# Layer norm one step earlier in the attention of 32 query heads

## What was changed

VectorE computes the moments two steps ahead of the turn and the normalized rows one step ahead; before, that was one step ahead and the same step. GpSimd's small operation for each tile moves along by one step. TensorE's and ScalarE's lists stay as they are, and so do the buffers.

```diff
@@ GpSimd
-            for t in turns[0]:
+            for t in turns[0] + turns[1]:
                 norm(t)
             for s in range(B):
...
-                for t in turns.get(s + 1, ()):
+                for t in turns.get(s + 2, ()):
                     norm(t)
@@ VectorE
             for t in turns.get(0, ()):
                 moments(t)
+                normalized(t)
+            for t in turns.get(1, ()):
+                moments(t)
             for s in range(STEPS2):
                 if s < B:
                     shift(s)
...
                     heads_low((s - 4) // 2)
-                for t in turns.get(s, ()):
+                for t in turns.get(s + 1, ()):
                     normalized(t)
                 if s < B:
                     total(s)
-                for t in turns.get(s + 1, ()):
+                for t in turns.get(s + 2, ()):
                     moments(t)
```

## What the kernel has to compute

```python
Q = query @ Wq + bq          # query = layernorm(x)
K = key @ Wk + bk            # key = value = ctx
V = value @ Wv + bv
scores = jnp.einsum('bhgqd,bhkd->bhgqk', Q, K) * scale
w = jax.nn.softmax(scores, axis=-1)
y = jnp.einsum('bhgqk,bhkd->bhgqd', w, V)
y = y.transpose(0, 3, 1, 2, 4).reshape(B, S, EMBED)
x = x + jnp.tanh(g_xattn[2]) * (y @ Wo + bo)
```

## Where the time went without the edit

| what | measured |
| --- | --- |
| median of three executions | 2685.19 us |
| the profiled execution | 2685.12 us, its span 2683.4 us |
| TensorE matmul busy, whole span | 2303.4 us, 86% |
| VectorE busy, whole span | 1895.1 us, 71% |
| from 1377 us to 1590 us of the span: waits of the turning matmuls for normalized rows | 19.7 us in 11 waits |
| granted TensorE clock, 1350 to 1400, 1400 to 1450, 1450 to 1500 us | 0.70, 0.93, 1.00 |
| VectorE, one operation: maximum of scores, subtraction | 1.22 us, 1.23 us |
| VectorE: low half of a turned tile; normalized rows | 0.68 us; 0.54 us |
| VectorE: moments of one tile, from the start of the statistics to the end of the last | about 1.05 us |
| VectorE: sum of exponents and reciprocal | 1.47 us |

### One profiled run, no edit

One profiled execution on the slowest core, in us unless ns is written; L12 is line 12 of the kernel. 1 busy time (PEld: TensorE's weight loads), 2 busy tenths in 40 slices (PEclk: granted clock), 3 DMA queues, 4 the chain that ended last, 5 costly groups with the idle time before them and its releaser, 6 DMA issues. The chain is left out here.

```text
span 2683.4 us, 42792 instructions
## 1 busy us (share of the span) xinstructions
PE 2303.4 (86%) x16277; PEld 1253.7 (47%) x16456; DVE 1895.1 (71%) x3049; ACT 1295.8 (48%) x2510; POOL 1120.2 (42%) x917
## 2 busy tenths in 40 slices
PE   2899999999999999679768974538888988799999
PEld 1565555555655555345444542113444444234444
DVE  6577767777677766567557768927888885787665
ACT  3344444444444444245424433336676775456665
POOL 1233232423243312123243433754655554466666
PEclk9999999999999999799879987558999999899999
DMA  4110101010101000100010000010000000220000
GB/s 165 40 41 1 40 2 40 1 41 2 41 1 40 20 14 1 66 24 25 1 58 5 5 0 24 0 56 17 24 17 17 25 9 1 72 71 17 16 17 16
DMA packets 25569, 72.01 MB, mean 27 GB/s; under 512 B 3154, under 2 KB 11986, under 8 KB 23052
## 3 DMA queue, kind: packets, MB, share of 16 engines
q1 hardware_dynamic: 25356, 69.14, 7.3%
HBM read 63.89 MB, written 4.19 MB: 25 GB/s over the span
## 5 line engine op out<-in xcount | busy, mean ns | idle before, releaser
L524 PE MATMUL a_ring<-a_w,a_ot 128*128 128x512 bf16 x1504 | 336.9, 381 | 2.0 <-issue 0.3
L450 PE MATMUL a_ring<-x_high,a_w 128*128 128x512 bf16 x961 | 296.6, 380 | 1.6
L3058 PE MATMUL f_ring<-f_xt,f_wgu 128*128 128x512 bf16 x877 | 230.0, 381 | 2.9 <-DVE f_part L3221 0.6
L3221 DVE SCALAR_TENSOR_TENSOR f_part<-f_ring,f_s_cols,f_part 128x512 f32<-128x512 f32 x224 | 167.9, 750 | 89.7 <-ACT f_part L3131 86.2
L392 POOL TENSOR_TENSOR a_q_r<-a_q_se,a_minus_half 128x16 f32<-128x16 f32 x32 | 92.8, 2901 | 327.5 <-DVE a_q_se L706 327.5
L524 PEld LDWEIGHTS a_ring<-a_w,a_ot 128*128 128x128 bf16 x1536 | 145.9, 98 | 174.8 <-issue 9.4
L3131 ACT ACTIVATE f_part<-f_ring,f_s_cols 128x512 f32<-128x512 f32 x224 | 153.3, 686 | 118.3 <-PE f_ring L3058 118.3
L2995 POOL TENSOR_TENSOR f_part<-f_part 128x512 f32<-128x512 f32 x112 | 159.5, 1424 | 118.2 <-DVE f_part L3221 118.2
L450 PE MATMUL a_ring<-x_low,a_w 128*128 128x512 bf16 x512 | 194.3, 380 | 1.8 <-issue 0.2
L434 PE MATMUL a_ring<-a_w,ctx_high 128*128 128x256 bf16 x1024 | 171.6, 275 | 25.0 <-DVE a_w L743 21.7
L581 ACT ACTIVATE a_sc<-a_sc 128x1024 f32<-128x1024 f32 x32 | 33.8, 1058 | 314.5 <-DVE a_sc L651 314.5
(11 more groups left out here) (377 smaller groups left out, 5538.4 us busy)
## 6 DMA issues: line engine op xcount, KB each, us to landing
staged<-in_w SPq DMA_DIRECT2D x8, 2560.0 KB, 23.0
staged<-in_f_w SPq DMA_DIRECT2D x14, 768.0 KB, 4.0
x_res<-in_x SPq DMA_DIRECT2D x4, 1024.0 KB, 10.1
ctx_f<-in_ctxT SPq DMA_DIRECT2D x4, 1024.0 KB, 14.7
e_c_f<-in_ctx SPq DMA_DIRECT2D x8, 512.0 KB, 3.3
a_rows_f<-in_ctx SPq DMA_DIRECT2D x16, 256.0 KB, 3.2
a_ct<-in_ctxT SPq DMA_DIRECT2D x16, 256.0 KB, 2.7
out_x<-x_res SPq DMA_DIRECT2D x16, 256.0 KB, 2.0
```

Of the source, the lines that this page charges most:

```text
L450: last = nc.tensor.matmul(out[:], wg[a][:, cols:cols + HD0], env.xt[b][:, c, (k % NS) * W:(k % NS + 1) * W], start=(c == 0 and i == 0), st ...
L524: last = nc.tensor.matmul(out[:], ot[a][:, h, t * P:(t + 1) * P], wg[b][:, WO0 + h * D:WO0 + (h + 1) * D], start=(h == 0 and i == 0), stop ...
L3058: last = nc.tensor.matmul(bank(key)[:], wgu[:, c, i, k * P:(k + 1) * P], xt[p][:, n % 2, k, :], start=(p == 0), stop=(p == 1))
L3221: nc.vector.scalar_tensor_tensor(acc, bank(key)[:], s_cols[:, s % C3, i, k:k + 1], acc, ALU.mult, ALU.add).then_inc(dve_out, 1)
```

## On the chip

Change in run time: -0.49%.

The changed kernel took 2671.78 us (median of six executions, 2669.01 to 2674.58 us) beside 2685.19 us for the kernel before. The ratio is 0.9951, with a 95% interval of 0.9939 to 0.9962: it is faster by 13.4 us. The profiled execution has a span of 2669.3 us, the one before 2683.4 us.

The account below looks back on a forecast made before the run. TensorE was taken to set the pace in most of the first 18 steps, idle 19.7 us awaiting VectorE's shift and rows. Keeping 8.5 + 4.5 = 13 us gave 2685.2 - 13 = 2672 us, range 2666 to 2679.5 us.

Parts of the forecast that it names:

- Steps 0 to 2 give 8.5 us of the 11.25 us of waits: Front of the attention stage: of 11.25 us of TensorE waits for VectorE, together about 8.5 us would be kept.
- The first wait, 3.64 us, is kept whole: Step 0: TensorE's wait of 3.64 us for the normalized rows should turn wholly into saved time.
- Step 1 returns about 0.9 us and step 2 some 4 us: Of step 1's 5.06 us about 0.9 comes back, VectorE being nearly full; with step 2's wait some 4 us more.
- Step 3 keeps 1 us of 2, since the queries wait for the low half: Step 3: about 1 us of some 2 kept, as queries await the last turned tile's low half behind the shift.
- The later steps give 3.5 us beyond step 3: Eight later waits, 8.4 us, were to give about 4.5 us, step 3's about 1 us among it.
- Step 9 keeps little: Step 9: little of its 1.35 us kept; VectorE enters the next shift without waiting, and moments now stand before it.
- Step 17 keeps little for the same reason: Step 17: little of its 1.35 us kept, with the same reason given as for step 9.
- The clock may come up sooner: First stretches: TensorE's clock, 0.70 and 0.93 of full, may rise sooner with less idling; in the range's lower part.
- The way to a slower kernel: Eight odd steps: moments delay each shift by 1.05 us, VectorE sets the pace, nothing kept, 2694 us; slower 0.03.

## Looking back

### Why the prediction was right

The main cause of the gain is the one forecast: TensorE stood idle for 19.7 us in eleven steps because VectorE made the normalized rows behind the shift of the scores, and with the rows made a step ahead these waits are zero. With the moments alone moved ahead and the rows left behind the shift the kernel took 2685.55 us, no gain against 2685.45 us for the kernel before beside it (an interval from 3.2 us faster to 2.1 us slower). The forecast was 2672 us, 13 us less; 2671.78 us was measured. Step by step:

- *Steps 0 to 2 give 8.5 us of the 11.25 us of waits.* The intervals between shifts gave 28.75 - 19.80 = 8.95 us. With the change made for the tiles of steps 0 to 3 alone, the kernel took 2675.51 us, 9.9 us less, where 9.5 us was forecast.
- *The first wait, 3.64 us, is kept whole.* That interval fell by more, 4.70 us, and the rise of the clock is a part of it that the forecast's sum left out. The scores of batch 1 began 9.51 us after the shift before the change and 3.15 us after it, 6.36 us sooner: 3.64 us are the wait, 2.19 us the values' projection ahead of the scores, which took 4.80 us at half clock (end of the turn at 1385.65 to 1390.45 us) and 2.61 us at full clock, and 0.46 us the turn itself (1.12 and 0.66 us). VectorE, with no idle time ahead of the next shift, let 4.70 of the 6.36 us through. How the 4.70 us are split depends on what is taken first. With the wait taken away first, at half clock, it is worth its 3.64 us and the clock 1.06 us. With the clock full first, the estimate for the interval is 10.69 - 2.19 - 0.46 = 8.04 us, and the wait is worth only 8.04 - 5.99 = 2.05 us, since VectorE ends second. A trace of the kernel in which the moments alone moved, with the same wait of 3.64 us, had a granted clock of 0.82 instead of 0.68 in this step, and the interval was 1.02 us shorter. The granted clock of the kernel before, where those values are projected, and of the changed kernel, in the five microseconds that hold them:

```profile
1385.00:1390.00 5.00, 5.00 (x47) 0.50 0.02 3
```

```profile
1380.00:1385.00 5.00, 5.00 (x68) 1.00 0.00 0
```

- *Step 1 returns about 0.9 us and step 2 some 4 us.* 3.96 us was right for step 2. Step 1 returned 0.29 us: I counted VectorE's 0.85 us of idle time, and did not see that its values' copy would wait 0.45 us for GpSimd's values block, so that it starts 3.52 instead of 3.00 us after the shift. This term was mis-sized.
- *Step 3 keeps 1 us of 2, since the queries wait for the low half.* It kept 0.99 us, with that wait at 3.29 us in the trace. In a second trace of the same kernel it kept 2.60 us with a wait of 3.28 us: the projection of the queries behind it took 4.36 us for 11 recorded matmuls in the first trace and 2.75 us in the second, so the clock of the projection sets this one.
- *The later steps give 3.5 us beyond step 3.* This term was mis-sized. The times between the shifts of steps 4 to 17 gave (37.13 + 5.75 + 14.10 + 37.13) - (34.75 + 7.22 + 12.72 + 34.46) = 4.96 us, more than that. Step 17 then took 3.3 us back, and 18 to 31 gave 2.4 us. With the change made for these tiles alone the kernel took 2682.44 us, 3.0 us less, but its trace has a clock drop in step 8 that made step 9 take 10.06 instead of 7.22 us. In a kernel whose clock stayed full here (rows made first in the step of their turn) steps 4 to 19 took 107.36 us, 5.51 us less than before. In the trace with the moments alone moved these steps gave 2.05 us, since four of the waits became shorter; so part of the later gain is the moments' new place and not the rows'. Two misses offset each other here: the steps were worth more, and a clock drop in step 16 was not in the sum. With the tile of step 11 alone put back, step 17 ran at full clock and took 6.26 us, so the drop costs 9.08 - 6.26 = 2.8 us.
- *Steps 18 to 31, which the sum did not have, gave 2.4 us.* Step 19 made 1.06 us of it (8.04 to 6.98 us, at full clock in both) and step 25 1.39 us (8.04 to 6.65 us). In step 25 the kernel before had a clock of 0.71 in the step ahead and 0.96 in it, and the changed one full clock. In other traces the short step of 6.65 us is step 27 or 29, or none, so this one moves with the clock and no wait was taken out of it.
- *Step 9 keeps little, since VectorE goes into the next shift without a wait and the moments stand in front of it.* In step 9 itself nothing was kept: the interval grew from 5.75 to 7.22 us, and with those moments taken out of it fell to 6.26 us, so 0.96 us is theirs. What ends second is seen in steps 8 and 9 together. Before the change and with those moments out of the way they took the same 13.14 us, though 1.35 us of waiting was gone. The chain from one shift to the second after it runs through the output projection of step 8, the turning of the probabilities, which began 8.64 us after the shift of step 8 in both kernels, ScalarE's exponents and VectorE's sum, and the tile's turn stands behind that turning in TensorE's list. VectorE's wait for the exponents ahead of the sum grew from 0.74 to 1.75 us. The sum before the change and after it:

```profile
1460.78 1.22 DVE L1964 TENSOR_REDUCE a_den<-a_sc 128x16 f32<-128x1024 f32 x1 [0.74 <-ACT a_sc L1870]
```

```profile
1448.57 1.22 DVE L1964 TENSOR_REDUCE a_den<-a_sc 128x16 f32<-128x1024 f32 x1 [1.75 <-ACT a_sc L1870]
```

From step 8 to step 11 only 27.24 - 26.82 = 0.42 us of 1.35 + 0.42 us of waits was kept.

- *Step 17 keeps little for the same reason.* The reason was wrong: no tile is turned in step 19, so no moments stand there. What lengthened step 17 was mostly the clock: at full clock steps 16 and 17 took 6.88 + 6.26 = 13.14 us, as before the change, and step 19 then 6.98 instead of 8.04 us. So of this wait of 1.35 us about 1.06 us is kept, two steps later.
- *The clock may come up sooner.* It did in steps 0 to 2 (0.68, 0.62 and 0.80 of full before, 1.00, 0.78 and 1.00 after), and it fell in step 16. How much of the gain of steps 1 and 2 is the clock's isn't shown.
- *The way to a slower kernel, VectorE as the pace in the odd steps with nothing kept (2694 us), did not come, but it was near:* its cost was 0.96 us in step 9. In steps 5, 7, 11, 13 and 15 the next shift follows the moments without idle time too, and it starts 1.37 to 1.47 us after the scores began, where 1.18 us is seen when it waits for them; so the moments delay it there by 0.2 to 0.3 us each, not by 1.05 us. VectorE's waits for the scores over the stage fell from 31.1 to 9.9 us:

```profile
L1956 DVE TENSOR_REDUCE a_mx<-a_s 128x16 f32<-128x1024 f32 x32 | 38.4, 1201 | 31.3 <-PE a_s L1776 31.1
L1956 DVE TENSOR_REDUCE a_mx<-a_s 128x16 f32<-128x1024 f32 x32 | 38.0, 1187 | 10.2 <-PE a_s L1776 9.9
```

The mechanism is the one forecast, and most of the gain is in steps 0 to 2. That the forecast and the measured time agree within 0.3 us is partly luck: the clock gave something in steps 0 and 25 and took 2.8 us in step 17, none of which was in the sum, and the runs of the same kernel made a second time have a median of 2673.34 us.

### What to carry to other kernels

A wait in the middle of an in-order list is worth only what the next wait behind it leaves: read off which engine is full in that very step. Here 10.2 of 19.7 us came back as waits for the shift and for a low half. Work that a slower partner asks for early in a step should stand ahead of the long chain in the list, or a step ahead where the list is full: with the rows made first in the step of their turn nine of the eleven waits were gone, and the other two, where VectorE was still at its last step when TensorE asked, needed the whole step. A small operation moved along with it is free only in steps with idle time in front of what follows; in step 9 it cost 0.96 us.

Compare two kernels step by step before a difference of 2 or 3 us is explained: here a clock drop in one step was worth 1.5 to 2.8 us, and the start of the stage moved by 3.1 us between two traces of one kernel.

### What the runs showed of the hardware

The granted TensorE clock switches between its two levels (1.2 and 2.4 GHz, 0.5 and 1.0 of full) within single steps, and one switch is worth as much as several removed waits. In the first trace of the changed kernel it fell in step 16, after TensorE had stood idle 1.27 us and 1.39 us with only the 1.13 us of the scores between; the output projection behind it took 4.53 us for 11 recorded matmuls. The second trace has the same drop, with 4.56 us. In step 8 the same two waits come, the clock stayed full, and the projection took 2.54 us for 11. Granted clock in two stretches of steps 7 and 8, and two of steps 15 and 16, of the changed kernel:

```profile
1435.00:1440.00 5.00, 3.73 (x39) 1.00 0.00 0
1440.00:1445.00 5.00, 3.45 (x24) 1.00 0.25 52
...
1490.00:1495.00 5.00, 3.73 (x32) 1.00 0.00 2
1495.00:1500.00 5.00, 3.27 (x14) 0.56 0.25 54
```

The busy time is nearly the same, the clock is not. Two more kernels show the same: with the change made for the later tiles alone the same waits of 1.27 and 1.39 us stand in step 8 and the clock fell there, and with the tile of step 11 put back they stand in step 16 and the clock stayed full. So the work near the drop does not decide it by itself. The Trainium skill, page "TensorE: Matmul & The Clock Gate", Part 1 on the clock gate, says that TensorE's recent activity releases a throttle and that the moment of it varies from run to run of the same kernel; the second trace's step 3, 7.03 instead of 8.64 us, agrees with such a scatter. The drop of step 16 was seen in two traces out of two, which suggests that it isn't all chance, but two traces don't show it. Which of the executions without a trace had it isn't known.
